# The second batch element of the first relu mixture is added, normalised and routed behind tile step 8 of the first, and its rows are scattered before the first's results are gathered

## The diff under test

The tasks of the second half move from between the two runs of tile steps to behind step SECOND = 8 of the first. GpSimd scatters the second half before it gathers the first half's results, and no longer the other way round. SyncE's order is as it was.

```diff
@@ -81,6 +81,7 @@
 KEEP = (26, 18, 10)
 EDGE = (5, 3)
+SECOND = 8
 B2_STEPS = 9
@@ -356,9 +357,10 @@
             t = lambda w, g: (st, w, g)
             if st is relus[0]:
                 before = [t(w, 0) for w in ROUTED]
-                between = [(gelus[1], "gadd", 1)] + rows_of(st, 1) + [t(w, 1) for w in ROUTED]
+                between = []
                 runs = ((0, NTL), (NTL, B * NTL))
                 along = {5: [t("rweights", 0)], NTL + 5: [t("rweights", 1)]}
+                along[SECOND] = [(gelus[1], "gadd", 1)] + rows_of(st, 1) + [t(w, 1) for w in ROUTED]
             else:
                 before = [k for b in range(B) for k in rows_of(st, b) + [t(w, b) for w in ROUTED]]
@@ -1650,9 +1652,9 @@
                 relu_scatter(st, 0)
                 if st is relus[0]:
                     gelu_gather(1, 1)
-                    relu_gather(0, 0)
                 relu_scatter(st, 1)
                 if st is relus[0]:
+                    relu_gather(0, 0)
                     for area in (czf, aw):
                         e.memset(area, 0.0).then_inc(SC["zeroed"], 1)
                 else:
```

## The program it belongs to

```python
x = x + 0.5 * _L0_ffn_ref(_layernorm(x, axis=-1), L0_ffn_router_w, ...)   # gelu mixture
x = x + 0.5 * _L1_ffn_ref(_layernorm(x, axis=-1), L1_ffn_w_router, ...)   # relu mixture

def _L1_ffn_ref(x, w_router, b_router, w1, b1, w2, b2):
    scores = jax.nn.softmax(x @ w_router + b_router, axis=2)
    expert_probs = jnp.max(scores, axis=2)
    expert_idx = jnp.argmax(scores, axis=2)
    h = jax.nn.relu(jnp.einsum('bsd,edh->ebsh', x, w1) + b1[:, None, None, :])
    y = jnp.einsum('ebsh,ehd->ebsd', h, w2) + b2[:, None, None, :]
    onehot = jax.nn.one_hot(expert_idx, E, dtype=x.dtype)
    out = jnp.einsum('ebsd,bse->bsd', y, onehot)
    return out * expert_probs[..., None]
```

## Where the time went without the edit

| what | value |
|---|---|
| median of 3 runs | 1261.08 us (1256.68 to 1264.72) |
| the profiled execution's own time | 1254.56 us |
| its span | 1252.7 us |
| TensorE busy | 917.3 us, 73% |
| VectorE, ScalarE, GpSimd busy | 733.2 us, 580.6 us, 572.5 us |
| granted TensorE clock, mean | 0.855 of full speed |
| result of a GpSimd gather of the relu stage (L1645), issue's end to landing | 2.5 us median, 2.5 to 3.7 |
| GpSimd memset of two areas (L1657), start and length | 727.25 us, 17.23 us |

### Its profile

One profiled execution on the slowest core, in us unless ns is written; L12 is line 12 of the kernel. 1 busy time (PEld: TensorE's weight loads), 2 busy tenths in 40 slices (PEclk: granted clock), 3 DMA queues, 4 the chain that ended last, 5 costly groups with the idle time before them and its releaser, 6 DMA issues. The chain is left out here.

```text
span 1252.7 us, 27374 instructions
## 1 busy us (share of the span) xinstructions
PE 917.3 (73%) x9784; PEld 601.9 (48%) x9784; DVE 733.2 (59%) x1936; ACT 580.6 (46%) x1238; POOL 572.5 (46%) x571
## 2 busy tenths in 40 slices
PE   2789816688888887589978453637888888884893
PEld 1689602122222223279955342325666666653572
DVE  5342666777787783342332425565788888885332
ACT  1255601366666667165534122565555666631241
POOL 1475145733333310504415372324787888871322
PEclk9999956699999998799989577856887989866896
DMA  6542131011121100133203111033111111110232
GB/s 230 153 135 67 34 66 34 1 35 35 35 35 35 35 1 1 39 128 115 69 26 91 34 56 43 4 133 82 41 41 41 37 41 35 32 51 33 66 82 71
DMA packets 118809, 72.69 MB, mean 58 GB/s; under 512 B 56333, under 2 KB 113429, under 8 KB 117784
## 3 DMA queue, kind: packets, MB, share of 16 engines
q1 hardware_dynamic: 112535, 58.36, 17.6%
q0 software_dynamic: 6144, 12.60, 3.5%
HBM read 37.06 MB, written 25.48 MB: 50 GB/s over the span
## 5 line engine op out<-in xcount | busy, mean ns | idle before, releaser
L1585 POOL TENSOR_TENSOR arena<-arena 128x512 f32<-128x512 f32 x126 | 215.0, 1725 | 85.2 <-ACT arena L1308 35.3
L1308 ACT ACTIVATE arena<-ps 128x512 f32<-128x512 f32 x256 | 143.5, 596 | 106.4 <-PE ps L1012 100.2
L1260 ACT ACTIVATE arena<-ps 128x1024 f32<-128x1024 f32 (+1 forms) x192 | 148.0, 811 | 78.3 <-PE ps L917 76.3
L1967 DVE TENSOR_TENSOR arena<-arena,ps 128x1024 f32<-128x1024 f32 x189 | 154.4, 858 | 18.4 <-PE ps L1025 17.5
L902 PE MATMUL ps<-arena 64*128 64x512 bf16 (+3 forms) x384 | 108.0, 354 | 59.9 <-DVE maxima L1901 22.6
L1901 DVE CUSTOM_DVE_ANT_0 arena<-ps,arena 128x512 f32<-128x512 f32 (+3 forms) x256 | 111.9, 488 | 51.8 <-PE ps L902 50.4
L1509 POOL TENSOR_SCALAR_AFFINE_SELECT arena<-arena 128x512 f32<-128x512 f32 x64 | 41.0, 640 | 183.9 <-ACT arena L1260 183.3
L1846 DVE COPY arena<-arena 128x512 f32 x92 | 46.5, 507 | 122.8 <-PE ps L785 111.8
L902 PEld LDWEIGHTS ps<-arena 64*128 64x128 bf16 x384 | 28.1, 95 | 179.4 <-DVE maxima L1901 90.0
L785 PE MATMUL ps<-arena 128*128 128x128 f32 x736 | 100.1, 279 | 13.7 <-ACT arena L1199 5.7
L1614 POOL DMA_INDIRECT xs_rows<-xn,gslot_of x64 | 62.4, 975 | 90.3 <-DVE gslot_of L1766 58.0
(11 more groups left out here) (235 smaller groups left out, 1666.9 us busy)
## 6 DMA issues: line engine op xcount, KB each, us to landing
arena<-xs_rows SPq DMA_DIRECT2D x8, 512.0 KB, 5.3
ys_rows<-arena SPq DMA_DIRECT2D x8, 512.0 KB, 3.5
ys_rows<-arena SPq DMA_DIRECT2D x8, 320.0 KB, 2.5
xs_rows<-arena SPq DMA_DIRECT2D x4, 512.0 KB, 7.3
arena<-up_dram SPq DMA_DIRECT2D x4, 512.0 KB, 7.8
arena<-dn_dram SPq DMA_DIRECT2D x4, 512.0 KB, 8.6
arena<-up_dram SPq DMA_DIRECT2D x2, 1024.0 KB, 6.4
arena<-dn_dram SPq DMA_DIRECT2D x2, 1024.0 KB, 8.4
```

The lines of the kernel that those rows point to most:

```text
L1260: e.activation(probT[:, m % 2, 2 * pair:2 * pair + 2, 0:w], ps[:, 2 + 2 * pair:4 + 2 * pair, 0:w], ACT.Exp, scale=SCALE).then_inc(AT["exp_ ...
L1308: e.activation(to, ps[:, 4 + n % 2, :].rearrange("p (d m t) -> p t m d", d=DBK, t=TU), ACT.Exp, scale=-1.0).then_inc(SC["decay_ready"], 1)
L1585: e.tensor_tensor(hsf[t % 3][:, cols], decayf[u % 2][:, t4 * W + cols.start:t4 * W + cols.stop], hsf[(t - 1) % 3][:, cols], ALU.mult).then ...
L1967: e.tensor_tensor(to, to, of, ALU.add).then_inc(SC["added"], 1)
```

## Timing with the edit

About level: a run takes 0.34% more time than it did.

The changed kernel takes 1265.99 us (median of 42 runs, 1255.95 to 1272.41), the kernel before 1261.0 us (median of 42, 1253.21 to 1271.22). The ratio is 1.0034, with a 95% interval of 1.0020 to 1.0048: about 4 us slower, a small loss and a clear one.

The account below looks back on a forecast made before the run. The prediction took one serial chain, with no engine full, to bound the kernel around the change; 11.4 - 0.4 - 1.8 - 1.5 = 7.7 us saved gave 1253.4 us, range 1246 to 1261.

Parts of the forecast that it names:

- the one on the memsets: First half's gather and the 17.23 us memsets start some 5 us later, end before second half's last tile, add nothing.
- The block stops the first half's steps, and the scatter's 11.4 us leave the path: Between the halves: the 21.3 us block stands mid first half, not shortened; the 11.4 us scatter runs under steps 9 to 17.
- The block waits 1.8 us for the gelu gather: Block needs gelu results arriving at 682.2 us, could start at 680.4, so it waits 1.8 us, counted against the gain.
- Steps 9 to 17 lose 1 to 2 us to the clock: First half's steps 9 to 17 follow the block at TensorE clock 0.50, losing an estimated 1 to 2 us over 15.5.
- The strongest way to the other side: Idle block leaves TensorE's clock at 0.50 through 27 steps, losing 10.8 us in place of 1.5; kernel ends about 1263 us.

## Review

### Why the prediction was wrong

The prediction was 1253.4 us, between 1246 and 1261; measured were 1265.99, 1.0034 of the kernel before.

**The main cause of the measured outcome.** GpSimd's two memsets, 17.2 us together, moved from where they were nearly over when VectorE multiplied the second half's 8 weights per partition by 0.5, to where they had 14.5 us left. That instruction, a tensor_scalar (a tensor and a constant), did not get done beside them: it ended when they ended, after 14.47 us in place of 1.86, and the tiles behind it stopped. With the same product made by a tensor_tensor (two tensors), beside the same memsets, it took 0.17 us and the kernel 1248.48 us, 0.9905 of the kernel before. With the memsets put ahead of the first half's gather the kernel took 1250.35 us; with the weights computed ten tile steps later, 1248.93 us. And with GpSimd's new order alone, the block of tasks left between the halves, the multiplication took 11.20 us and the kernel 1271.9 us, 1.0096 of the time before. The Trainium skill has the rule, on the page SBUF — State Buffer, section Who interferes with whom: a tensor_scalar can run in a mode that uses VectorE's second pair of SBUF ports, which GpSimd shares, and whoever gets the pair first holds it for the whole instruction, while a tensor_tensor contends only with a GpSimd instruction that reads SBUF. By that rule the memsets, which only write, hold the tensor_scalar and not the tensor_tensor, and the traces agree: 14.47 against 0.17 us. What the runs show is which instruction waits and for what; that the ports are the reason, and that this tensor_scalar was in such a mode, no run shows by itself.

**The step that failed** is the one on the memsets: they "start some 5 us later, and still end before the second half's last tile, so they add nothing". Both facts were roughly right (8.7 us later by the trace's clock, 2.6 us on the stage's own clock; the end at 753.2 us, the last tile at 773.7), and the conclusion was not. What counted was not when the memsets end against the tiles but against one instruction of VectorE in between. At the same time the tiles came 10.1 us earlier, so the memsets and the tile steps moved towards each other by 12.7 us, and the multiplication's wait grew by 12.6 us. The prediction put this term at nothing; it was 12.6 us, more than all that the change won. The sign was in the trace of before: that line's four executions took 0.17, 0.17, 0.17 and 1.86 us, and the long one ended with the memsets, at 744.5 us. The prediction didn't speak of it.

**The block stops the first half's steps, and the scatter's 11.4 us leave the path.** Right. The scatter ran from 709.7 to 719.6 us, under steps that ended at 724.1, and the load followed 0.4 us after the last copy, as the first half's last store came before it in SyncE's order.

**The block waits 1.8 us for the gelu gather.** Right: 1.70 us in the trace.

**Steps 9 to 17 lose 1 to 2 us to the clock.** Wrong in sign, small in size: they took 14.8 us, 0.8 us less than before. Of this 0.6 us is that TensorE had made step 9's first product during the block, so that VectorE could copy it at once; before, VectorE was idle for 0.59 us there. The granted clock over the 14.8 us was 0.93 of full speed, against 0.96 before. These windows of the kernel after give busy us of TensorE, its weight loads, VectorE, ScalarE and GpSimd, then the granted clock:

```profile
686.40:709.40 23.00, 8.82 (x41) 6.90 (x42) 13.11 (x61) 3.27 (x8) 0.00 (x0) 0.60 0.05 11
709.40:724.20 14.80, 13.69 (x79) 10.18 (x79) 5.56 (x17) 5.94 (x20) 7.71 (x8) 0.93 0.23 71
738.00:754.00 16.00, 1.78 (x8) 1.03 (x9) 15.62 (x6) 1.14 (x5) 15.21 (x2) 0.63 0.00 1
```

The clock was low during the block (0.60 on average, 0.50 from 694 us on), still at 0.50 from 709.4 to 711 us, and at 1.00 from 713 us (0.50 is the lower of its two levels, 1.2 of 2.4 GHz). So it came back within 4 us of the tiles running on, and cost them nothing that shows. The expected gain was worth 11.4 - 0.4 - 1.7 + 0.8 = 10.1 us, not 7.7, as the trace has it.

**The strongest way to the other side** was named as the clock, 27 steps that lose 0.4 us each, for 1263 us. The time was near that, by another way. In the second half the clock was at 0.65 from 729 to 733 us, behind the wait for the load (before, 0.60 at the same place), and at 1.00 from 733 to 740. In the last window of the rows, in which TensorE was busy for 1.78 of 16 us, it fell to 0.50, and was back at 1.00 from 760 us on. So the long low stretch followed the standstill, and was not left over from the block.

**The sum as measured**: 10.1 us won up to the second half's first copy, 13.2 us lost up to its last (43.91 - 30.72), of which the multiplication is 12.6 and slower steps after the standstill about 0.6. That makes 3.1 us of loss; behind it 0.2 us came back, which gives the stage's 2.95. The ratio's interval says 2.5 to 6 us (0.2 to 0.48% of 1261), and 2.95 lies inside it. With the tensor_tensor, and so with no wait, the stage was 11.9 us shorter than before: the 10.1 us won and the 1.7 us that the kernel before lost to the same wait. The kernel as a whole was 0.95% faster, about 12 us (7.6 to 16.4 by the interval). So the gain that the prediction forecast was there to be had, and the wait took it.

### What to carry to other kernels

When work is moved on one engine, check what it will now run beside on every other, not only whether it still ends in time; here VectorE's tensor_scalar stood still beside GpSimd's long memsets, even for 8 numbers per partition. An instruction whose longest execution is many times its median (here 1.86 us against 0.17) is worth a look before anything near it is moved: here it marked a collision whose size hung on timing alone, and the change made it grow from 1.86 to 14.47 us. The cure may be one instruction: another form, or a place a few steps away, turned a loss of 0.3% into a gain of about 1%.

### What the runs showed of the hardware

The waiting multiplication shows as busy time in the profile, not as idle: in the kernel after, VectorE's row for 738 to 754 us says 15.62 of 16 us busy, and no wait on GpSimd is in the list of waits. Only its length against its own median gives it away.

It ended with the memsets each time that it came up beside them: 0.02 to 0.03 us behind their end, after 1.86, 11.20 and 14.47 us.

It did not get in between two memsets. The view of the memsets' line in the kernel after (ns: shortest, median, longest; first and last start) shows that they are 3.5 and 13.8 us long, and the second began at 739.4 us:

```profile
L1659 POOL MEMSET arena<- x2: 3536/8655/13774, 736.0 to 739.4; 128x4096 f32 x1, 128x16384 bf16 x1
```

The multiplication began to wait at 738.77, in the first, and still waited through all of the second. This is one case in one trace; in the other two with a long wait, it came up within the second memset.

Beside indirect DMAs that GpSimd issues, the same instruction was held at times, and briefly. With GpSimd's new order alone it took 0.33 us in the first half, and with the memsets first 0.42 us in the second, not 0.17; both times it had come up 0.5 to 0.6 us into GpSimd's instruction, and ended with it (at 680.39 and 741.05 us). But in the kernel after, first half, it came up 0.1 us into such an instruction, and with the memsets first, first half, 0.5 us into one, and took 0.17 us both times. What decides this was not tested.
